# Edge layers that map single edges before summing, loads issued earlier, roots moved off or later on GpSimd

### Which function is being tuned?

```python
hid = silu(edge_scalars @ fc_w1 * s);  w = hid @ fc_w2 * s      # weights of each edge
es, ev = h_s[edge_src], h_v[edge_src]                           # gathered rows
m_s1 = w1 * es * e0
m_s2 = w4 * einsum('eci,ei->ec', ev, e1) / 3
m_v1 = (w2 * es)[:, :, None] * e1[:, None, :]                   # outer product, 64 x 3
m_v2 = w3[:, :, None] * ev * e0[:, :, None]
m_v3 = w5[:, :, None] * cross(ev, e1[:, None, :]) / 2           # layer 3 only
agg = segment_sum(concat(...), edge_dst);  out = agg @ lin2     # linear map of the sums
```

### Which lines change?

- Edge layers: the messages of each edge are turned by plain transposes, mapped by the layer's weights, and only then summed by the 0/1 matrix. The outer product is no longer written 192 columns wide ahead of the map: its 64-column factor is mapped to 32 columns, and VectorE multiplies these by the three edge components afterwards (`spread_outer`). The row numbers are loaded one round ahead of the other edge data, into four slots and after the preparation three chunks back; the sums run two rounds after the map. The multiplication that makes the edge weights is split in two halves of 64 rows.
- The edge attributes and vectors are laid out on the host so that a chunk is one piece for each partition; unit vectors are computed once in setup, stored, and loaded in `edge_logits`, whose power on GpSimd covers 8 columns in place of 12. Its stages are reordered.
- `node_pre` and node layer 1 take the square root on ScalarE and the reciprocal on VectorE; node layers 2 and 3 keep the power on GpSimd, a round later. All node layers norm and store a round or two later.

```diff
@@ def edge_layer(layer): loads
+                    def load_ids(s):
+                        sp.wait_ge(pre_step.sem, pre_step.after((s.g - 3) * 2))
+                        sp.dma_start(ids[s.quad][:], inp["edge_idx"][bass.ds(s.g, 1)].rearrange("o p t -> (o p) t")) \
+                            .then_inc(ids_in[s.quad].sem, 16)
...
-                    pipeline(sp, chunks, [(load_edges, 0), (lambda s: store_sums(sp, s, s.g, layer, res), 4)])
+                    pipeline(sp, chunks, [(load_ids, 0), (load_edges, 1), (lambda s: store_sums(sp, s, s.g, layer, res), 6)])
@@ TensorE
+                    def turn_part(s, k):
...
+                        for t in range(TILES):
+                            last = pe.transpose(psum[0:n, b, t * P:(t + 1) * P],
+                                                mid[s.slot][:, t, k * P:k * P + n], ident)
...
                         for k in range(2):
-                            last = pe.matmul(psum[:, 2 + k, 0:2 * w_cols], hid_p[:, k * P:(k + 1) * P],
-                                             W(f"fc2_{layer}"), start=True, stop=True)
+                            for h in range(2):
+                                last = pe.matmul(psum[:, 2 + h, k * w_cols:(k + 1) * w_cols],
+                                                 hid_p[h * 64:(h + 1) * 64, k * P:(k + 1) * P],
+                                                 W(f"fc2_{layer}", (h * 64, h * 64 + 64), (h * w_cols, h * w_cols + w_cols)),
+                                                 start=True, stop=True)
...
                     def sums(s):
...
-                        for k in range(parts):
...
-                            for t in range(TILES):
-                                last = pe.matmul(psum[:, SEG[k], t * P:(t + 1) * P],
-                                                 mid[s.slot][:, t, k * P:(k + 1) * P], seg[s.slot][:, t, :],
-                                                 start=True, stop=True)
+                        for t in range(TILES):
+                            last = pe.matmul(tiled(6, cols)[:, t], segs[s.quad][:, t, :], rows[s.slot][:, t, 0:cols],
+                                             start=True, stop=True)
...
+                    def linear(s):
...
                         for t in range(TILES):
...
-                            pe.matmul(post[:, t, 0:v_at + 96], mid_t[s.slot][:, 0, cut], W(f"pa{layer}"),
-                                      start=True, stop=False)
-                            pe.matmul(post[:, t, v_at:v_at + 96], mid_t[s.slot][:, 1, cut], W(f"pb{layer}"),
-                                      start=False, stop=False)
                             if crossed:
-                                pe.matmul(post[:, t, v_at:v_at + 96], mid_t[s.slot][:, 3, cut], W("pd3"),
-                                          start=False, stop=False)
-                            last = pe.matmul(post[:, t, v_at + 32:v_at + 96], mid_t[s.slot][:, 2, cut], W(f"pc{layer}"),
-                                             start=False, stop=True)
+                                pe.matmul(to[:, t, v_at:cols], mid_t[0:96, 2, cut], W("lc3"), start=True, stop=True)
+                            pe.matmul(to[:, t, 0:v_at + C1], mid_t[:, 0, cut], W(f"la{layer}"),
+                                      start=not crossed, stop=True, skip_group_check=crossed)
+                            last = pe.matmul(to[:, t, v_at + C1:cols + C1], mid_t[:, 1, cut], W(f"lb{layer}"),
+                                             start=not crossed, stop=True, skip_group_check=crossed)
...
-                    pipeline(pe, chunks, [(hidden, 0), (sums, 2), (weights, 0), (second, 3)])
+                    pipeline(pe, chunks, [
+                        (hidden, 0), (lambda s: turn_part(s, 0), 2), (lambda s: turn_part(s, 1), 2), (sums, 4), (weights, 0),
+                        *[(lambda s: turn_part(s, 2), 2)][:parts - 2], (linear, 2)])
@@ VectorE
+                    def spread_outer(s):
...
+                        k = chain.did(dve.tensor_tensor(
+                            spread_o[:], spread(r[:, :, cols:], 2, shape), spread(attr[s.quad][:, :, 1:4], 3, shape),
+                            ALU.mult).then_inc(chain.sem, 1))
...
+                        chain.did(dve.tensor_tensor(vec, vec, spread_o[:], ALU.add).then_inc(chain.sem, 1))
...
-                    pipeline(dve, chunks, [(message, 1), (prepare, 0)])
+                    pipeline(dve, chunks, [(message, 1), (spread_outer, 3), (prepare, 0)])
@@ def node_layer(layer): GpSimd
                     pipeline(pool, chunks, [
                         (lambda s: gather_sums(pool, s, layer, sum_step, sum_steps), 0),
-                        (lambda s: root(pool, s, 32, TILES, sum_step, sum_steps, root2_sb), 2)])
+                        *[(lambda s: root(pool, s, 32, TILES, sum_step, sum_steps, root2_sb), 3)][:layer - 1]])
@@ def node_layer(layer): ScalarE, layer 1
+                    def roots(s):
...
+                        act.activation(st[:, 36:40], st[:, 32:36], ACT.Sqrt).then_inc(root2_sb.sem, 1)
@@ def node_pre(): GpSimd
-                    pipeline(pool, chunks, [
-                        (lambda s: place_rows(pool, s, (0, 1)), 0),
-                        (lambda s: root(pool, s, 32, 2 * TILES, pre_step, pre_steps, root_sb), 0)])
+                    pipeline(pool, chunks, [(lambda s: place_rows(pool, s, (0, 1)), 0)])
@@ def edge_logits(): GpSimd
-                        roots(s, 32 if both else 36, 44)
+                        roots(s, 32 if both else 36, 40)
```

More of the change, by code:

```diff
@@ L243, in gnn_kernel @@
         ready = signal("ready", 1, 1)
-        attr_in = slots("attr_in", 16)
+        attr_in, unit_in = slots("attr_in", 16), slots("unit_in", 16)
+        all_vec_in, length_sb = signal("all_vec_in", 16, 0), signal("length_sb", 1, 0)
         idx_in = slots("idx_in", 16)
-        edge_in = slots("edge_in", 48)
+        scal_in, place_of_in = slots("scal_in", 16), slots("place_of_in", 32)
+        ids_in = [signal(f"ids_in_{k}", 16, 2) for k in range(4)]
+        edges_in = [signal(f"edges_in_{k}", 64, 0) for k in range(4)]
         rows_in, rows_b_in = slots("rows_in", 64, 0), slots("rows_b_in", 64, 0)
@@ L414, in edge_layer @@
             table, scalars = e_rows[layer], inp[f"scal_e{layer}"]
-            steps = 10 + 4 * crossed
-            SEG = (4, 5, 0, 4)
+            steps = 9 + 4 * crossed
+            cols, row_steps = v_at + 96, 2
+            PART = ((0, P), (1, P), (0, 96))
             with ExitStack() as own, nc.Block() as block:
                 erow = [sb(f"erow_{layer}_{k}", [P, TILES, EROW + 65], own=own) for k in range(4)]
-                mid = two(f"mid_{layer}", [P, TILES, parts * P], own=own)
-                mid_t, hid_p = two(f"mid_t_{layer}", [P, parts, CHUNK], own=own), sb(f"hid_p_{layer}", [P, 2 * P], own=own)
+                mid = two(f"mid_{layer}", [P, TILES, 256 + 96 * crossed], own=own)
+                mid_t, hid_p = sb(f"turned_{layer}", [P, parts, CHUNK], own=own), sb(f"hid_p_{layer}", [P, 2 * P], own=own)
+                segs = [sb(f"segs_{layer}_{k}", [P, TILES, P], own=own) for k in range(4)]
+                rows, spread_o = two(f"rows_{layer}", [P, TILES, cols + C1], own=own), sb(f"spread_o_{layer}", [P, TILES, 3, C1], own=own)
@@ L421, in edge_layer @@
                 res = two(f"res_{layer}", [P, TILES, SUM_COLS[layer]], own=own)
+                ids = [sb(f"ids_{layer}_{k}", [P, 2 * TILES], I32, own=own) for k in range(4)]
                 @block.sync
                 def _(sp):
-                    def load_edges(s):
[L426 to L431, removed]
+                    def load_ids(s):
+                        precompute(sp, pre_step.after((s.g - 3) * 2))
+                        sp.wait_ge(ready.sem, 1)
+                        sp.wait_ge(pre_step.sem, pre_step.after((s.g - 3) * 2))
+                        sp.dma_start(ids[s.quad][:], inp["edge_idx"][bass.ds(s.g, 1)].rearrange("o p t -> (o p) t")) \
+                            .then_inc(ids_in[s.quad].sem, 16)
+                    def load_edges(s):
+                        precompute(sp, hid_mm.after(s.g - 1), pre_step.after((s.g - 1) * 2))
@@ L463, in hidden @@
                     def hidden(s):
-                        precompute(pe, edge_in[s.slot].after(s.half + 1), hid_sb.after(s.g))
+                        precompute(pe, scal_in[s.slot].after(s.half + 1), hid_sb.after(s.g), part_sb.after(parts * (s.g - 3) + 2))
                         pe.wait_ge(ready.sem, 1)
-                        pe.wait_ge(edge_in[s.slot].sem, edge_in[s.slot].after(s.half + 1))
+                        pe.wait_ge(scal_in[s.slot].sem, scal_in[s.slot].after(s.half + 1))
                         pe.wait_ge(hid_sb.sem, hid_sb.after(s.g))
+                        pe.wait_ge(part_sb.sem, part_sb.after(parts * (s.g - 3) + 2))
                         pe.matmul(bank(1, P, 2 * P), W(f"fc1_{layer}"), scal_e[s.slot][:, :],
```

(119 more changed lines are left out.)

255 lines of the change are left out of this document (125 added, 130 removed).

### What does the profiler show before the change?

The page is one execution under the profiler, slowest core; times in us unless marked ns, Lnnn a source line. Parts: engine busy times, 40 slices in busy tenths (PEclk is TensorE's granted clock), DMA queues, the critical chain, the costliest instruction groups (busy, mean ns, idle before and its releaser), DMA issues. The chain is left out here.

```text
span 8193.9 us, 175198 instructions
## 1 busy us (share of the span) xinstructions
PE 6335.3 (77%) x40416; PEld 5496.1 (67%) x40416; DVE 6192.2 (76%) x20178; ACT 4115.9 (50%) x9706; POOL 5064.6 (62%) x4620
## 2 busy tenths in 40 slices
PE   3668777876668888889996668999566699998555
PEld 2556665665556666678886667888555589997444
DVE  5868888887769999956666785666688777775877
ACT  2445555553335555544446774444566644543444
POOL 4878888884545555545556885555566544444777
PEclk9988888885569999999998899999777799998565
DMA  6743333336843333335556774444455544443555
GB/s 173 235 151 88 88 88 88 88 85 189 224 134 118 115 119 115 119 104 128 126 124 181 216 219 129 124 125 120 148 174 173 163 113 119 119 119 111 164 164 156
DMA packets 910326, 1133.85 MB, mean 138 GB/s; under 512 B 458416, under 2 KB 546422, under 8 KB 910032
## 3 DMA queue, kind: packets, MB, share of 16 engines
q1 hardware_dynamic: 728080, 827.75, 32.5%
q0 software_dynamic: 182144, 304.94, 16.4%
HBM read 664.82 MB, written 471.67 MB: 139 GB/s over the span
## 5 line engine op out<-in xcount | busy, mean ns | idle before, releaser
L454 POOL DMA_INDIRECT erow<-e_rows,edge_idx x1176 | 1244.0, 1058 | 1223.7 <-issue 1127.1
L675 POOL DMA_INDIRECT agg<-seg_rows,node_idx x1568 | 1549.0, 988 | 667.3 <-issue 481.6
L724 POOL TENSOR_TENSOR stats<-stats,power 128x8 f32<-128x8 f32 (+1 forms) x588 | 747.8, 1272 | 600.6 <-DVE stats L712 313.8
L403 PE MATMUL banks<-w_all,xt 128*128 128x128 f32 (+1 forms) x2352 | 547.2, 369 | 616.3 <-DVE y L949 136.7
L489 PEld LDWEIGHTS banks<-seg,mid 128*128 128x128 f32 x7840 | 929.1, 193 | 15.2
L489 PE MATMUL banks<-seg,mid 128*128 128x128 f32 x7840 | 930.4, 276 | 0.0
L403 PEld LDWEIGHTS banks<-w_all,xt 128*128 128x128 f32 x2352 | 424.1, 244 | 721.2 <-issue 708.0
L537 ACT ACTIVATE mid_t<-banks 128x512 f32<-128x512 f32 x980 | 585.2, 597 | 312.3 <-PE banks L489 309.7
L612 POOL DMA_INDIRECT row_of_dram<-where x392 | 440.3, 1123 | 361.4 <-DMA where<-place_dram 263.3
L406 PE MATMUL banks<-w_all,xt 128*128 128x128 f32 x3528 | 647.2, 335 | 0.0
L406 PEld LDWEIGHTS banks<-w_all,xt 128*128 128x128 f32 x3528 | 608.8, 251 | 0.0
(11 more groups left out here) (273 smaller groups left out, 17343.8 us busy)
## 6 DMA issues: line engine op xcount, KB each, us to landing
x_rows<-xo SPq DMA_DIRECT2D x294, 324.0 KB
xin<-x_rows SPq DMA_DIRECT2D x294, 324.0 KB
e_rows<-ets SPq DMA_DIRECT2D x294, 322.0 KB
dst_row<-in_dst_flat SPq DMA_DIRECT2D x294, 256.0 KB
xin<-in_x SPq DMA_DIRECT2D x196, 324.0 KB, 3.2
seg_rows<-res SPq DMA_DIRECT2D x196, 322.0 KB
seg_rows<-res SPq DMA_DIRECT2D x98, 384.0 KB
seg_rows<-res SPq DMA_DIRECT2D x98, 338.0 KB
```

The costliest lines, as they stand in the source:

```text
L403: pe.matmul(flat[:, to + k * cols:to + (k + 1) * cols], of[:, k * P:(k + 1) * P], W(w_s), start=True, stop=True)
L454: pool.indirect_dma_start(erow[s.quad][:, t, 0:EROW], None, table, bass.IndirectOffsetOnAxis(idx[s.slot][:, t:t + 1], 0),).then_inc(rows_i ...
L675: pool.indirect_dma_start(agg[s.quad][:, t, 0:SUM_COLS[layer]], None, seg_rows[layer], bass.IndirectOffsetOnAxis(node_idx[s.slot][:, t, 0: ...
L724: pool.tensor_tensor(st[:, at + n:at + 2 * n], st[:, at:at + n], power[:, 0:n], ALU.pow) \
```

### What were the times without the change?

| | before |
|---|---|
| median of 3 runs | 8224.6 us (8214.0 to 8227.3) |
| profiled execution, its own time | 8195.7 us |
| its span in the profile | 8193.9 us |
| mean granted TensorE clock | 0.875 of full |
| TensorE busy | 6335.3 us (77%) |
| VectorE busy | 6192.2 us (76%) |
| ScalarE busy | 4115.9 us (50%) |
| GpSimd busy | 5064.6 us (62%) |

### Did it help?

Run time went down by 4.6%.

The changed kernel takes 7834.3 us (median of 8 runs, 7824.3 to 7845.6) beside 8215.5 us for the kernel before on the same chips: a ratio of 0.9535, 95% interval 0.9524 to 0.9546, or 381 us less. The spans in the two profiles are 7829.8 and 8193.9 us.

What follows compares the result with a forecast made beforehand. Edge layers bound by TensorE, edge_logits and node layer 1 filled by GpSimd; gains of 290, 130, 70, 55 and 50 us less some 60 for deeper pipelines and about 10 in setup, net 525: 7700 us, range 7550 to 7910.

Steps and rivals of the forecast that it cites:

- TensorE bounds the edge layers.: Edge layers: TensorE, busy 95% in layer 1 and 100% in layer 3 at full clock, sets 7.8 and 9.4 us a chunk.
- A chunk of layers 1 and 2 goes to 6.3 us, 290 us in all.: Edge layers 1 and 2: a chunk falls from 7.8 to 6.3 us, 1.5 us x 196 chunks, 290 us.
- The forecast's own sum for TensorE: Edge layers 1 and 2, a chunk: transposes 1.0, map 1.9, sums 1.2, weights unchanged 1.8, together 5.9 us.
- The earlier row numbers let GpSimd reach its floor of 5.7 us.: Edge layers 1 and 2: four gathers, 1.16 us and 0.28 idle each, floor 5.7 us; earlier row numbers should allow it.
- Layer 3 goes from 9.4 to 8.1 us a chunk, 130 us.: Edge layer 3: TensorE comes to 7.8 us, VectorE must fit too; 8.1 us a chunk taken, 130 us gained.
- `edge_logits` is filled by GpSimd and gains what the power loses.: edge_logits: GpSimd fills 13.2 us a chunk; power from 2.38 to 1.67 us gives 0.7 us x 98, 70 us.
- Node layer 1 gains 55 us when GpSimd is rid of the root.: Node layer 1: GpSimd fills 6.2 us a chunk; without the power VectorE and ScalarE bind near 5.6, 55 us.
- Node layer 3 doesn't appear in the sum.: Node layer 3: the prediction gave it no gain or loss of its own.
- The way to end slower: Edge layers: less dense TensorE gets half its clock, 5.9 us becomes near 11.8, about 8700 us; slower overall 0.05.
- Node layer 2 and `node_pre` were to give 50 us: Node layer 2 and node_pre: may together give 50 us.
- 60 us for the deeper pipelines: Two more rounds in each edge layer and one in the others cost some 60 us.
- a caution of 0.4 us a chunk: Edge layers 1 and 2: 6.3 us a chunk was taken where TensorE's terms came to 5.9 us.

### Why was the prediction right, and which of its terms were not?

The prediction said 7700 us, 7550 to 7910, faster. The kernel took 7834 us: the direction and the range held, the gain was 381 us and not 525. The main cause is the edge layers. Put alone into the kernel before, they bring 8215.3 down to 7738.4 us, 477 us.

- **TensorE bounds the edge layers.** Right for the kernel before. It was 95% busy at full clock in layer 1 before and after, and a chunk went from 7.8 to 5.7 us as its records went from 54 to 42. Mapping single edges makes the summed rows 161 columns wide and not 384, so the sums fell from 24 records and 2.84 us a chunk to 8 and 1.26. Of the 477 us, 86 go when the split of the edge weights is taken out of the changed kernel, and 25 when the row numbers are loaded late again. The rest, some 366 us, is left to the mapping before the sums, with VectorE's narrower outer product and the new layout of the attributes; these three were not tried apart. In the changed kernel GpSimd has no room left in layers 1 and 2 either (279 gathers in 400 us, 1.13 us each and 0.31 between), so which of the two engines holds these layers at 5.7 us is open.
- **A chunk of layers 1 and 2 goes to 6.3 us, 290 us in all.** Right mechanism, too small a size: 5.7 us, 389 us in the two layers. The forecast's own sum for TensorE was 5.9 us; it took 6.3, and the 0.4 us on top were not needed. That is the larger part of the miss. The sum itself left the first multiplication and the edge weights at 1.8 us "unchanged", but the weights were split into two halves of 64 rows, and both together took 1.3; the transposes, forecast at 1.0 us, took 1.4 with a wait for ScalarE in them. With the weights whole again the kernel took 7920.5 us, 86 more: 22 and 20 us in edge layers 1 and 2, 49 in layer 3. Split, 8 records of 192 columns take 0.92 us; whole, 4 of 384 columns take 1.45, though the columns streamed are the same number. The Trainium skill (TensorE: Matmul & The Clock Gate, Part 3: Packing small matmuls) says that multiplications of fewer than 128 rows, placed in different parts of the array, run in it at the same time. By that rule the piece would halve at best, an estimate; the trace shows 0.63 of it, so it agrees in direction.
- **The earlier row numbers let GpSimd reach its floor of 5.7 us.** GpSimd's round did come to 5.7 us, but the early load had little weight in it. With the row numbers as late as before the kernel took 7859.4 us, 25 more.
- **Layer 3 goes from 9.4 to 8.1 us a chunk, 130 us.** Too large a gain: 8.7 us a chunk and 84 us in all. Neither TensorE (84%) nor VectorE (82%) is full. In the trace VectorE waits 1.4 us a chunk for ScalarE's copy of the gathered rows (103.9 us in 72 waits), which stands near the end of ScalarE's round, and TensorE 1.1 us ahead of the map for ScalarE's copy of the third turned part (78.2 us in 74). That these waits make the missing 0.6 us was read from the trace and not tried; that TensorE is on the ring is shown, since 0.5 us more on it cost 0.5 us a chunk.
- **`edge_logits` is filled by GpSimd and gains what the power loses.** The trace agrees, at a smaller size; it was not tried alone. 68 records in 100 us became 71, so 13.2 us a chunk became 12.7. The power of 8 columns took 1.86 us on average and not 1.67, beside 2.38 for 12. All up to edge layer 1 gained 54 us with setup and `node_pre` in it, and 42 to 50 in the five other traces where this part is unchanged. 70 us had been put down for `edge_logits` alone.
- **Node layer 1 gains 55 us when GpSimd is rid of the root.** Wrong: 635 us before, 631 to 639 after, though GpSimd's share fell from 80 to 60%. The forecast took the busiest engine for the only limit. It made room, but ScalarE then waited for the store of the rows two chunks back, 1.4 us a chunk (98.0 us in 70 waits), because the stores were moved two rounds back. With them one round earlier the stage took 613 us, and with two 632, as the loads then stood behind stores. The transfers ran at 215 to 225 GB/s in all variants and 217 before; in `node_pre` of the same trace they reached 240. What sets the last 613 us is open.
- **Node layer 3 doesn't appear in the sum.** This is the step that failed, before all others. It lost 182 us. VectorE's order there changed from combine, bias, before to bias, before, combine. Its step "before" adds rows that TensorE mixes; TensorE may mix chunk g only when chunk g-2 is combined, to have the bank free. In the old order VectorE combines chunk g-1 meanwhile. In the new one combining comes last, so TensorE starts to mix as VectorE ends its round, and VectorE stands still for 2.9 us a chunk. With the old order put back in this layer alone and the rounds left as they were, the stage took 679.7 us and the kernel 7657.6, 177 less. The forecast put this stage at nothing: it had looked at which engine does the root and at the rounds, and not at the order within a round.
- **The way to end slower**, TensorE at half its clock in the edge layers, didn't come: the granted clock stayed 1.00 there, with TensorE 83 to 95% busy.

So the terms missed on both sides: +99 us on edge layers 1 and 2, -46 on layer 3, -58 on node layer 1, -182 on node layer 3. Node layer 2 and `node_pre` were to give 50 us; node layer 2 gave 23. Against all stood 60 us for the deeper pipelines, a cost that lies inside the stage times above and can't be told apart there. That the time still fell inside the range is in part luck: a caution of 0.4 us a chunk in the largest term stood against a stage that was left out. With the order of node layer 3 put back the kernel took 7657.6 us.

### What carries over to other kernels?

In a pipeline by rounds, write down for each engine what it waits for within one round, in the listed order, and not only how many rounds lie between two stages: one swapped pair cost 177 us here, with every engine at 65% or below. A wait that grows isn't yet a cause: ScalarE waited 3.4 us a chunk for a store in the slow stage, and 3.7 us in the mended one. And where loads and stores share a queue, a stage that is made later needs its stores made later too, or the loads stand behind them (240 us in node layer 2).

### What did the runs show of the hardware?

- Two halves of 64 rows, issued one after the other into different banks, took 0.92 us for 8 records of 192 columns; whole, 4 records of 384 columns, as many in all, took 1.45 us. There were 0.17 and 0.23 us without a TensorE record ahead of and behind the halves. The Trainium skill (TensorEngine Tiling, Key Properties) says that a change of the tiling mode drains TensorE; the two gaps agree with that, but nothing here tells them from a wait of the sequencer.
- A float transpose of 128 columns leaves one record where a multiplication leaves two, and four took 0.60 to 0.66 us, so 0.15 us each beside 0.12 us a record in the sums of before.
